# Linear attention plus ternary layer: fp32 scores from four row tiles in place of stacked fp16 parts, with a new order of the chunk stages

### What does this kernel compute?

```python
xn = _layernorm(x)
q, k, v = xn @ Wq.T, xn @ Wk.T, xn @ Wv.T            # split in 16 heads, chunks of 128
phi_q, phi_k = elu(q) + 1.0, elu(k) + 1.0
kv = einsum('bhncd,bhnce->bhnde', phi_k, vh)          # S_prev, Z_prev: sums over earlier chunks
A = einsum('bhncd,bhnsd->bhncs', phi_q, phi_k)        # the scores
A = where(tril, A, 0.0)
num = einsum('bhncs,bhnse->bhnce', A, vh) + einsum('bhncd,bhnde->bhnce', phi_q, S_prev)
den = A.sum(-1) + einsum('bhncd,bhnd->bhnc', phi_q, Z_prev) + EPS
attn = (num / den[..., None]) @ Wp.T + bp
xq = quantise_4bit(xn @ H)                            # H: Hadamard / sqrt(512), one scale a token
out = x + attn + xq @ ternary(weight).T
```

### What was edited?

The high and low parts of phi_k and phi_q and the stacks, with their transfers, are gone. The scores of a chunk are 16 fp32 products of 32 x 128 by 32 x 128, straight from phi_k and phi_q: head h of each four is read at partitions 32h to 32h+31 and written to bank h of a tensor of four banks, ps_r. The banks of ps_r also serve the projections, two value tiles, a Hadamard tile, two transposes of keys, and the transposes of the next group's input. The key transposes stand ahead of the chunks; the last value projection stands in chunk 0; the output projections stand one chunk later (those of chunks 0 and 1 in chunks 2 and 3, that of chunk 2 at the end); the masks of a chunk stand together on VectorE, and the four bn_stats stand in chunk 1.

```diff
-        ps_t = [bank("ps_t0"), bank("ps_t1")]
-        ps_p = [bank("ps_p0"), bank("ps_p1")]
+        ps_r = ctx.enter_context(nc.psum_tensor("ps_r", [P, HPB, E], F32))
         ps_y = [bank("ps_y0"), bank("ps_y1")]
-        ps_kv, ps_o = bank("ps_kv"), bank("ps_o")
+        ps_t, ps_o = bank("ps_t"), bank("ps_o")
+        ps_qt, ps_kv = ps_t[:].bitcast(F16)[:, 0:E], ps_t[:, E // 2:E // 2 + KC * HEAD_DIM]
+        ps_p = ps_x = [ps_r[:, h, :] for h in range(HPB)]
+        ps_v, ps_u = [ps_p[2], ps_p[3], ps_y[0][:], ps_y[1][:]], [ps_o, ps_p[0]]
...
 # SyncE
-                stack_parts(k_stack, k_stacked, k_hi, khi_ready, (0, 2))
-                stack_parts(k_stack, k_stacked, k_lo, klo_ready, (1,))
...
-                stack_parts(q_stack, q_stacked, q_hi, qhi_ready, (0, 1))
-                stack_parts(q_stack, q_stacked, q_lo, qlo_ready, (2,))
...
 # GpSimd
-                        pool.tensor_tensor(lo[:, m, :], phi[:, m, :], hi[:, m, :], ALU.subtract).then_inc(lo_ready, 1)
...
 # ScalarE
-                    act.activation(hi[:, m, :], phi[:, m, :], ACT.Copy).then_inc(hi_ready, 1)
...
 # VectorE
-                mask_scores(0, 0)
-                mask_scores(0, 1)
                 for j in range(TILES):
-                    mask_scores(j, 2)
-                    mask_scores(j, 3)
+                    for m in range(KC):
+                        mask_scores(j, m)
+                    if j >= 2:
+                        add_projections(i, j - 2)
                     if j:
                         divide(j - 1)
-                    if j == 2 and not last:
-                        layer_norm_stats(i + 1, 2)
-                        layer_norm_stats(i + 1, 3)
                     if j == TILES - 1 and not last:
                         low_part(i + 1, 0)
                         low_part(i + 1, 1)
...
                     dve.tensor_tensor(s_sum[:], ...)
...
                     if j < TILES - 1:
                         quantise(j + 1)
-                    if j < TILES - 1:
-                        mask_scores(j + 1, 0)
-                        mask_scores(j + 1, 1)
                     if j == 1 and not last:
-                        layer_norm_stats(i + 1, 0)
-                        layer_norm_stats(i + 1, 1)
-                    if j in (1, 2):
-                        add_projections(i, j - 1)
...
+                        for t in range(TILES):
+                            layer_norm_stats(i + 1, t)
...
 # TensorE
-                for t in range(TILES - 1):
-                    project_v(t)
-                    hadamard(t)
-                    if t == 1:
-                        denominators()
+                project_v(0)
+                hadamard(0)
+                project_v(1)
+                hadamard(1)
                 transpose_k(0)
-                hadamard(TILES - 1)
-                project_v(TILES - 1)
+                denominators()
+                hadamard(2)
+                transpose_k(1)
+                transpose_k(2)
+                hadamard(3)
+                transpose_k(3)
+                project_v(2)
+
+                def scores(j):
+
+                    if j == 0:
+                        pe.wait_ge(u_pairs, 2 * TILES * (i + 1))
+                        pe.wait_ge(ktok_ready, TILES * (i + 1))
+                        pe.wait_ge(v_ready, TILES * i + 2)
+                        pe.wait_ge(q_ready, KC * (i + 1))
+                    else:
+                        pe.wait_ge(a_ready, KC * (TILES * i + j))
+                    for m in range(KC):
+                        for h in range(HPB):
+                            rows = slice(h * HEAD_DIM, (h + 1) * HEAD_DIM)
+                            mm = pe.matmul(ps_r[:, h, m * CHUNK:(m + 1) * CHUNK], phi_k[rows, m, cols(j)],
+                                           phi_q[rows, m, cols(j)], start=True, stop=True, skip_group_check=True)
+                    mm.then_inc(a_full, 1)
...
+                for j in range(TILES):
+                    scores(j)
+
+                    pe.wait_ge(u_ready, TILES * i + j + 1)
+                    pe.wait_ge(s_ready, 5 * i + j + 1)
+                    if j:
+                        pe.wait_ge(qt_ready, TILES * i + j)
+                    for k in range(KC):
+                        last_t = pe.transpose(ps_qt[:, cols(k)], u_low16[:, j, k * P:(k + 1) * P], ident16[:])
+                    last_t.then_inc(qt_full, 1)
+                    if j == 0:
+                        project_v(TILES - 1)
+                    if j >= 2:
+                        project_out(i, j - 2)
+                    carried_values(j)
+
+                    pe.wait_ge(qt_ready, TILES * i + j + 1)
+                    if j == 1:
+                        pe.wait_ge(ffn_drained, TILES * i + 1)
+                    elif j:
+                        pe.wait_ge(both_ready, TILES * i + j - 1)
+                    for k in range(KC):
+                        mm = pe.matmul(ps_o[:], qt[:, j % 2, cols(k)], tern_t[:, k, :],
+                                       start=(k == 0), stop=(k == KC - 1))
+                    mm.then_inc(ffn_full, 1)
+                    key_values(j)
+                    if j == TILES - 1 and not last:
+                        transpose_x(i + 1, 0)
+                        transpose_x(i + 1, 1)
+                    chunk_values(j)
+                if not last:
+                    transpose_x(i + 1, 2)
+                    transpose_x(i + 1, 3)
+                project_out(i, TILES - 2)
```

More of the change, by code:

```diff
@@ L35 @@
 CHUNK = 128
-STACK = 3 * HEAD_DIM
-STACK_DMAS = 3 * HPB
 TILES = 4
@@ L150, in layer_kernel @@
         both = sb("both", [P, 1, E], F32)
-        raw = [d[:, 2 * i:2 * i + 2, :, :].bitcast(F32).rearrange("p a (b c) n -> p (a b) (c n)", b=2)
-               for d in (q_stack, k_stack) for i in range(2)]
+        raw = [phi_q[:, :, :], phi_k[:, :, :], z_cum[:, :, :], v_tok[:, :, :]]
         raw_ffn = a_sb[:, :, :]
@@ L370, in step @@
             def step(i, first, last):
[L372 to L377, removed]
-                        pool.tensor_tensor(lo[:, m, :], phi[:, m, :], hi[:, m, :], ALU.subtract).then_inc(lo_ready, 1)
-                        if phi is phi_k and m == KC - 1 and not first:
-                            add_residual(i - 1, TILES - 1)
+                if not first:
+                    add_residual(i - 1, TILES - 1)
                 last_butterfly(i, 0)
@@ L453, in _ @@
                     act.wait_ge(wt_full, n + 1)
-                    act.activation(hi[:, k, :], ps_w[n % len(ps_w)][:], ACT.Copy, scale=w_inv[:, w:w + 1]).then_inc(wt_hi, 1)
+                    act.activation(hi[:, k, :], ps_w[n % len(ps_w)], ACT.Copy, scale=w_inv[:, w:w + 1]).then_inc(wt_hi, 1)
                     n += 1
             def step(i, first, last):
[L460 to L465, removed]
-                    act.activation(hi[:, m, :], phi[:, m, :], ACT.Copy).then_inc(hi_ready, 1)
                 for w, full, parts, ready in ((1, k_full, k_parts, k_ready), (0, q_full, q_parts, q_ready)):
@@ L484, in step @@
                                        scale=-1.0).then_inc(parts, 1)
[L485 to L488, removed]
                 def keys_by_token(j):
                     act.wait_ge(kt_full, TILES * i + j + 1)
-                    wait(act, kv_full, TILES * i + j - 1)
-                    act.activation(k_tok[:, j % 2, :], ps_t[0][:], ACT.Copy).then_inc(ktok_ready, 1)
+                    act.activation(k_tok[:, j, :], ps_k[j % 2], ACT.Copy).then_inc(ktok_ready, 1)
                 if first:
@@ L502, in step @@
                 wait(act, y_full, TILES * i)
+                wait(act, kv_full, TILES * i)
                 def values(t):
                     act.wait_ge(v_full, TILES * i + t + 1)
-                    act.activation(v_tok[:, t, :], ps_v[t % 2][:], ACT.Copy, scale=V_SCALE).then_inc(v_ready, 1)
+                    act.activation(v_tok[:, t, :], ps_v[t], ACT.Copy, scale=V_SCALE).then_inc(v_ready, 1)
                 def hadamard_odd(t):
@@ L511, in hadamard_odd @@
                     act.activation(u_odd[:], pairs(ps_u[t % 2])[:, :, 1, :], ACT.Copy).then_inc(u_odd_ready, 1)
-                for t in range(TILES - 1):
[L514 to L517, removed]
-                    if t == 1:
-                        act.wait_ge(den_full, i + 1)
-                        wait(act, inv_stored, 16 * i)
-                        act.activation(den[:], ps_y[1][:], ACT.Identity, bias=eps_scaled[:, 0:1]).then_inc(den_ready, 1)
-                keys_by_token(0)
-                hadamard_odd(TILES - 1)
-                values(TILES - 1)
+                values(0)
+                hadamard_odd(0)
+                values(1)
+                hadamard_odd(1)
+                keys_by_token(0)
+                act.wait_ge(den_full, i + 1)
+                wait(act, inv_stored, 16 * i)
+                act.activation(den[:], ps_y[1][:], ACT.Identity, bias=eps_scaled[:, 0:1]).then_inc(den_ready, 1)
+                hadamard_odd(2)
```

(160 more changed lines are left out.)

56 lines of the change are left out of this document (17 added, 39 removed).

### Where does the old version spend its time?

One profiled execution on the slowest core, in us unless ns is written; L12 is line 12 of the kernel. 1 busy time (PEld: TensorE's weight loads), 2 busy tenths in 40 slices (PEclk: granted clock), 3 DMA queues, 4 the chain that ended last, 5 costly groups with the idle time before them and its releaser, 6 DMA issues.

```text
span 2252.0 us, 56672 instructions
## 1 busy us (share of the span) xinstructions
PE 2160.3 (96%) x20818; PEld 1255.2 (56%) x20818; DVE 1865.1 (83%) x3146; ACT 1229.9 (55%) x2103; POOL 1384.2 (61%) x1245
## 2 busy tenths in 40 slices
PE   5999999999999999999999999999999999999998
PEld 3555555555555555555555555555555555555554
DVE  7878888888888888888888888788888888888886
ACT  4556545556555565555565455555555654555653
POOL 4656566665566565666655665656666556756556
PEclk8999999999999999999999999999999999999999
DMA  3343224442234432244422344422444223444223
GB/s 118 95 114 79 71 76 112 112 112 68 60 97 112 112 90 73 62 112 112 112 75 62 87 112 112 104 63 60 111 112 112 75 65 84 112 112 108 67 58 106
DMA packets 166794, 208.35 MB, mean 93 GB/s; under 512 B 15984, under 2 KB 114416, under 8 KB 166768
## 3 DMA queue, kind: packets, MB, share of 16 engines
q1 hardware_dynamic: 166768, 208.01, 35.2%
HBM read 72.68 MB, written 34.60 MB: 48 GB/s over the span
## 4 chain that ended last, share of the span: by engine, by line
PE 58%; DVE 21%; SPq 9%; issue 4%; DMA 4%; ACT 3%; DVEq 0%; POOL 0%; POOLq 0%
PE ps_p L827 15%; PE ps_o L827 15%; SPq L277 9%; DVE phi_q L660 8%; PE ps_y L998 6%; PE ps_p L933 6%; PE ps_o L977 5%; PE ps_y L992 5%; DVE z_cum L680 4%; DMA q_stack<-xn 3%; DVE z_cum L669 3%; PE ps_t L792 3%; DVE a_sb L723 2%; PE ps_t L882 2%; PE ps_kv L957 2%
## 5 line engine op out<-in xcount | busy, mean ns | idle before, releaser
L378 POOL TENSOR_TENSOR k_lo<-phi_k,k_hi 128x512 f16<-128x512 f32 x128 | 166.1, 1298 | 357.7 <-ACT k_hi L466 357.7
L723 DVE TENSOR_TENSOR a_sb<-ps_p,causal 128x512 f32<-128x512 f32 x512 | 325.7, 682 | 40.6 <-PE ps_p L933 40.1
L392 POOL TENSOR_TENSOR y_lo<-y_sb,y_hi 128x512 f16<-128x512 f32 x128 | 148.4, 1160 | 320.4 <-ACT y_hi L529 320.4
L478 ACT ACTIVATE phi_e<-ps_p,g_neg 128x512 f32<-128x512 f32 x256 | 175.4, 685 | 215.1 <-PE ps_p L827 215.1
L669 DVE TENSOR_TENSOR_SCAN z_cum<-phi_k,z_carry 128x512 f32<-128x512 f32 x128 | 236.8, 1850 | 8.1 <-DVE phi_k L660 0.5
L378 POOL TENSOR_TENSOR xn<-phi_q,xn 128x512 f16<-128x512 f32 x128 | 164.9, 1289 | 125.2 <-ACT xn L466 125.2
L933 PE MATMUL ps_p<-q_stack,k_stack 96*128 96x128 f16 x2048 | 180.4, 221 | 52.5 <-DMA q_stack<-xn 35.2
L660 DVE SCALAR_TENSOR_TENSOR phi_k<-phi_e,phi_scale,phi_z 128x512 f32<-128x512 f32 x128 | 99.1, 774 | 124.7 <-ACT phi_e L483 124.7
L539 ACT ACTIVATE qt<-ps_t 128x512 f16<-128x512 f16 x128 | 75.7, 592 | 231.6 <-PE ps_t L947 231.5
L480 ACT ACTIVATE phi_z<-ps_p,phi_scale,g_qk 128x512 f32<-128x512 f32 x256 | 197.4, 771 | 0.0
L827 PE MATMUL ps_p<-xt_hi,wk_hi 128*128 128x512 f16 x512 | 194.8, 380 | 2.0 <-DVE wp_lo L631 2.0
(11 more groups left out here) (172 smaller groups left out, 5431.0 us busy)
## 6 DMA issues: line engine op xcount, KB each, us to landing
q_stack<-xn SPq DMA_DIRECT2D x384, 128.0 KB, 2.4
x_in<-in_L_attn_x_dram SPq DMA_DIRECT2D x32, 1024.0 KB, 7.9
k_stack<-k_hi SPq DMA_DIRECT2D x256, 128.0 KB, 2.4
z_cum<-den_rows SPq DMA_DIRECT2D x128, 256.0 KB, 4.9
out_dram<-xb SPq DMA_DIRECT2D x32, 1024.0 KB, 4.4
k_stack<-k_lo SPq DMA_DIRECT2D x128, 128.0 KB, 2.4
q_stack<-in_L_attn_Wq_dram SPq DMA_DIRECT2D x1, 1024.0 KB, 7.4
q_stack<-in_L_attn_Wk_dram SPq DMA_DIRECT2D x1, 1024.0 KB, 9.6
```

The source lines that it names most:

```text
L378: pool.tensor_tensor(lo[:, m, :], phi[:, m, :], hi[:, m, :], ALU.subtract).then_inc(lo_ready, 1)
L392: pool.tensor_tensor(y_lo[:, j % 2, :], y_sb[:, 0, :], y_hi[:, j % 2, :], ALU.subtract).then_inc(ylo_ready, 1)
L478: act.activation(phi_e[:, m % 2, :], ps_p[m % 2][:], ACT.Relu, scale=g_neg[:, w:w + 1]).then_inc(parts, 1)
L723: dve.tensor_tensor(a_sb[:, m, :].rearrange("p (h n) -> p h n", h=HPB), ps_p[m % 2][:].rearrange("p (h n) -> p h n", h=HPB), causal[:, :]. ...
```

### What were the times without the change?

| | |
|---|---|
| median of 3 runs (lowest, highest) | 2255.35 us (2253.43, 2256.66) |
| the profiled execution | 2253.84 us, span 2252.0 us |
| PE (TensorE matmul) busy | 2160.3 us, 96% |
| PEld (weight load) busy | 1255.2 us, 56% |
| DVE (VectorE) busy | 1865.1 us, 83% |
| ACT (ScalarE) busy | 1229.9 us, 55% |
| POOL (GpSimd) busy | 1384.2 us, 61% |
| mean granted TensorE clock | 0.995 |
| DMA | 208.35 MB, mean 93 GB/s |
| scores, L933: PE busy, idle before | 180.4 us x2048; 52.5 us |
| masks, L723: DVE busy | 325.7 us x512 |
| low parts of phi_k and phi_q, L378: POOL busy | 166.1 + 164.9 us |

### What was predicted before the run?

TensorE was taken to bound the kernel. Per group, 3.5 us later u_round plus a 2.59 us output projection (6.1 us), less about 2 us returned, gave +4.1 us, 32 times +130 us: 2385 us, range 2270 to 2450.

### Faster or slower?

New time over old: 1.0889, so slower.

The changed kernel takes 2455.43 us (median of 4, 2455.12 to 2455.78) against 2255.01 us: ratio 1.0889, 95% interval 1.087 to 1.0908. It is 200.4 us slower, 6.3 us for each of 32 groups.

What follows compares the result with a forecast made beforehand.

Steps and rivals of the forecast that it cites:

- the main mechanism: In each group the new order costs time on VectorE, so the last u_round comes about 3.5 us later.
- a return of time that was counted on: Per group: removed wait, slack and key transposes moved forward to where the reciprocal holds the scores, about 2 us back.
- That the row tiles overlap: Scores of a chunk: four row tiles overlap like the values' column tiles, about 1.0 us instead of 1.1 us.
- For tiles that do not overlap: Smaller slow-side risk: scores wholly one after another, 12 us more a group, about 2750 us; no separate chance given.
- That VectorE's work in the chunks ends 3.5 us later: First mask to last u_round: 2.3 us idle, 0.6 us later masks, 0.6 us for the added projection; about 3.5 us.
- That TensorE has one more output projection, 2.59 us, behind the last u_round: End of each group: one more output projection on TensorE after the last u_round than before, 2.59 us.
- That about 2 us a group return: Before the scores: removed wait, slack and key transposes moved forward under the reciprocal give back about 2 us a group.
- the VectorE term: Chunks of each group: VectorE's stretch to the last u_round lengthens, so that comes about 3.5 us later.
- The strongest other side (faster VectorE closes the waits): VectorE's phi_q work and masks speed up without GpSimd's subtractions; 1.6 us a group off, 2205 us; faster 0.19.

### Why was the prediction wrong?

The direction was right and the main mechanism too; the size was not, as a return of time that was counted on came only by half. The forecast was 2385 us, +130 us, with 2450 us as its upper end; the kernel took 2455.43 us, +200 us.

**The main cause.** The new order moves TensorE's work out of the stretches in which it had to wait for VectorE and GpSimd, and TensorE waits instead: its waits grew from 52.3 to 231.4 us, 179 of the 200 us. Putting the work back, with the same fp32 row tiles and the same banks (the last value projection ahead of the first scores, the two output projections ahead of the transposes of u_round, GpSimd's order to match), gave 2304.43 us: 151 of the 200 us came back, and the waits fell to 99.7 us.

**That the row tiles overlap: right.** The forecast put the scores of a chunk at 1.0 us, by the overlap of the column tiles; they took 1.10 us. A pair of passes on the full array takes 0.22 us in this trace (the carried product, 8 passes in 0.89 us), so 16 products one after another would be an estimated 3.56 us: the tiles run 3.2 times as fast. The Trainium skill, "TensorE: Matmul & The Clock Gate", section "Measured speedup vs the span model", gives 3.07 times for four row tiles of 32 rows and 512 columns; the trace agrees, at 128 columns in fp32. With the scores in a single bf16 pass the matmuls of a chunk's scores fell from 1.17 to 0.41 us (first start to last end) in chunks 1 to 3, 73 us in all, but the kernel still took 2454.66 us: the wait for u_round (the rounded input of the ternary product, from VectorE) grew by 71 us. So the time in these chunks was VectorE's, and not the price of fp32 scores. (For tiles that do not overlap the forecast put 12 us a group, about 2750 us; with its own 2385 us that adds up to about 2770 us.)

**That VectorE's work in the chunks ends 3.5 us later: the right mechanism, a little too small.** The forecast made this of 2.3 us of idle time in chunk 0, 0.6 us until all scores of the chunk are there and 0.6 us for the added projection. From the start of the first scores to the end of the last u_round it took 24.63 us (1209.23 to 1233.86) against 20.48 us (1113.47 to 1133.95), 4.15 us more. The first mask started 1.24 us behind the first score instead of 0.44 us, 0.80 us more; the idle time in chunk 0 was 2.59 us.

**That TensorE has one more output projection, 2.59 us, behind the last u_round: right.** Before, TensorE was still in an output projection when the last u_round ended at 1133.95, and turned to it at 1134.96, 1.01 us later:

```profile
1134.96 0.22 PE ps_t L947 x4
```

From there to the next group's first key projection it took 8.93 us (to 1143.89). Now TensorE waits for u_round, and from its end it takes 11.53 us (1233.86 to 1245.39), 2.60 us more.

**That about 2 us a group return: the step that failed.** The forecast counted on the removed transfer wait (1.1 us) and on slack and key transposes moved forward. The slack of 1.01 us at the last u_round did return. The transfer wait did not: the first scores start 38.33 us behind the group's first key projection (1170.90 to 1209.23), before 38.29 us (1075.18 to 1113.47). They wait now for VectorE's last butterfly (u_pair, which reads the last Hadamard tile out of PSUM), and this stands behind the 3.35 us reciprocal, and that behind the denominators. This chain had been hidden by the transfer; its last instruction before, and the first scores, which waited for the transfer:

```profile
1112.61 0.41 DVE L688 TENSOR_TENSOR u_pair<-ps_o,u_odd 128x256 f32<-128x256 f32 x1
1113.47 0.62 PE L933 MATMUL ps_p<-q_stack,k_stack 96*128 96x128 f16 x8 [1.10 <-DMA q_stack<-xn]
```

It ended 0.4 us ahead of the transfer. It now ends 0.44 us later in the group: its last instruction starts after 37.87 us (1208.77 - 1170.90), before after 37.43 us (1112.61 - 1075.18). The denominators already start 0.45 us later (29.92 us against 29.47 us), behind the first key transpose, 0.54 us, which was moved ahead of them. TensorE reached the scores earlier and waited 2.38 us instead of 1.10 us. The sum is 4.15 + 2.60 - 1.01 + 0.04 = 5.8 us a group where 4.1 us was forecast: 54 us of the 70 us that were missed. Of these, some 33 us are the return, 1.0 us instead of 2 us, and 21 us the VectorE term, 4.15 us instead of 3.5 us.

**The clock: not in the forecast.** After the 2.4 us wait TensorE's granted clock fell in 12 of 31 groups, about 1.5 us each, 19 to 21 us in all, in a kernel whose mean clock had been 0.995. With the last value projection put into that wait and nothing else changed, the clock was 0.995 again and the kernel took 2407.52 us. Without the clock's part the time would have been inside the range.

**The strongest other side (faster VectorE closes the waits) did not come.** VectorE did get faster: phi_q takes 747 ns instead of 1490 ns once GpSimd no longer subtracts beside it, the scan 1.29 us instead of 1.85 us, in all 193 us less. But this lies in the projections, where VectorE then idled 0.95 us for the denominators and 2.24 us for a Hadamard tile. In the chunks a mask takes 680 ns as before (682 ns).

**What of the 49 us stays.** With all the work put back TensorE still waits 42.1 us for the added projection (VectorE makes the four bn_stats, 2.46 us, just ahead of that chunk's masks) and 38.7 us for s_diag, the state that GpSimd lays out for the carried product. The forecast had no term for GpSimd; with the value projection alone put back, 71.8 us were waits for s_diag, and with GpSimd making that of chunk 0 ahead of two of its additions 31.0 us, and the kernel took 2359.38 us instead of 2407.52 us. Splitting the bn_stats over two chunks, as before, was not tried. The Trainium skill, "TensorEngine Tiling (Array Packing)", section "Restrictions and Gotchas", says that different row tiles write to different PSUM banks and cannot access the same bank at the same time. All kernels with row tiles here did, and no run tried another way. The four banks are then full for a chunk, so its scores and masks come in one block; no run separates what this costs, and TensorE shows no wait for a mask.

### What carries over to other kernels?

Before work of a nearly full engine is moved, find what ends last at the place that it leaves and at the place it goes to: a removed wait gives time only if the next chain that ends there ends earlier, and here the stack transfer and VectorE's last butterfly ended within half a microsecond of each other. If one engine's order changes, those of the others have to follow: the output projections moved alone made the kernel 26 us slower, all moves with GpSimd's order to match made it 151 us faster. Price a wait of 2 us on TensorE also by what its clock does behind it.

### What did the runs show of the hardware?

- Four fp32 row tiles of 32 x 128 on four banks: 16 products in 1.10 us, 3.2 times as fast as the estimate for one after another, from the full-array price of 0.22 us a product. From the first start to the last end it is 1.17 us in fp32 and 0.41 us in one bf16 pass (0.61 us at the lowered clock).
- A wait of 2.4 us on TensorE, after 44 us without one (862.04 to 905.88 us in one group), was followed by a granted clock of 0.62 to 0.70 over the next 5 us in 12 of 31 groups, that is, by the lower of the two levels (1.2 of 2.4 GHz) for most of it; the scores then took 2.09 us instead of 1.17 us. In the three kernels whose longest wait in the groups was 1.6 us or less the mean clock was 0.995; in the four with waits of 2.0 us or more in every group it was 0.969 to 0.987. The kernel before, at 0.995, had two groups of 31 with a fallen clock: one behind its only transfer wait of 2.5 us (0.59 from 154.5 to 158.5 us), the other behind one of 1.1 us (0.55 from 1458.5 to 1462 us), as long as those of the other groups. So the length of a wait alone does not say whether the clock falls.
- VectorE's phi_q took 747 ns without a GpSimd subtraction beside it and 1490 ns with one. The Trainium skill, "GPSIMD Engine Reference", section "1. Specifications", says that the SBUF interfaces are shared with VectorE, with contention where a VectorE instruction has two SBUF inputs, as phi_q has; the two durations agree with that.
